# First rotation product of each attention unit ahead of its first score tile, and the projection stage's norm on ScalarE

### What is the reference?

```python
h = concat([x @ W + pe, txt], axis=1)
h = h + attention(layernorm(h))     # 8 heads of 16, relative positions with rel_shift, softmax
h = h + expert_ffn(layernorm(h))    # top-2 routing over 8 experts, hidden width 512

def _layernorm(x, axis=-1, eps=1e-05):
    m = jnp.mean(x, axis=axis, keepdims=True)
    v = jnp.var(x, axis=axis, keepdims=True)
    return (x - m) / jnp.sqrt(v + eps)
```

### What does the change do?

`R0` is put ahead of `S0` in the order of each unit that prepares another one (it stood behind `S0`). In the projection, VectorE no longer writes the normed rows; it computes `off = -mean * rstd` for each row, and ScalarE computes `xn = rstd * h1 + off` in four activations of 128x128.

```diff
 PLAN = {
-    0: "R0", 2: "R1", 5: "M0", 6: "PRE", 7: "R2 PRE", 9: "PRE X0",
+    2: "R1", 5: "M0", 6: "PRE", 7: "R2 PRE", 9: "PRE X0",
...
 def unit_order(extra):
 
-    maxima, steps = iter(MAXIMA), []
+    maxima, steps = iter(MAXIMA), [("R", 0)]
     for n in range(STEPS):
         steps.append(("S", n))
...
-        var, std, rstd = ([sb(f"{n}2_{k}", [P, TC]) for k in range(NC)] for n in ("var", "std", "rstd"))
+        var, std, rstd, off = ([sb(f"{n}2_{k}", [P, TC]) for k in range(NC)] for n in ("var", "std", "rstd", "off"))
+        s_off = sem("off")
...
             def _(act):
                 def turn(r, k, nth, has):
                     after = (k + 1) % NC
+                    if has(0):
+                        act.wait_ge(s_off, r + 1)
+                        for t in range(TC):
+                            ins = act.activation(xn[k][:, t, :], h1[k][:, t, :], ACT.Identity, bias=off[k][:, t:t + 1],
+                                                 scale=rstd[k][:, t:t + 1])
+                        ins.then_inc(s_xn, 1)
                     if has(1):
                         act.wait_ge(s_var, r + 2)
                         act.activation(std[after][:, :], var[after][:, :], ACT.Sqrt).then_inc(s_std, 1)
...
                     if has(0):
                         dve.wait_ge(s_std, r + 1)
                         step(dve.reciprocal(rstd[k][:, :], std[k][:, :]))
-                        for t in range(TC):
-                            ins = dve.tensor_scalar(xn[k][:, t, :], h1[k][:, t, :], mv[k][:, t, 0:1],
-                                                    rstd[k][:, t:t + 1], ALU.subtract, ALU.mult)
-                        ins.then_inc(s_xn, 1)
+                        dve.scalar_tensor_tensor(off[k][:, :], mv[k][:, :, 0], -1.0, rstd[k][:, :], ALU.mult,
+                                                 ALU.mult).then_inc(s_off, 1)
```

### What does the profiler show before the change?

One profiled execution on the slowest core, in us unless ns is written; L12 is line 12 of the kernel. 1 busy time (PEld: TensorE's weight loads), 2 busy tenths in 40 slices (PEclk: granted clock), 3 DMA queues, 4 the chain that ended last, 5 costly groups with the idle time before them and its releaser, 6 DMA issues. The chain is left out here.

```text
span 4301.5 us, 93287 instructions
## 1 busy us (share of the span) xinstructions
PE 3868.7 (90%) x32414; PEld 2271.7 (53%) x32415; DVE 2712.8 (63%) x4755; ACT 1987.9 (46%) x3520; POOL 760.5 (18%) x778
## 2 busy tenths in 40 slices
PE   3999999999999999999999999999999999740698
PEld 2555545554555455555555455545554555440697
DVE  3666666666666666666666666666666666470243
ACT  1455545554555455544455455545554555320354
POOL 1111111111111111111111111111111111117444
PEclk8899999999999999999999999999999999865899
DMA  3011111110111111101110111101111000365321
GB/s 125 23 35 37 32 31 32 38 32 25 35 37 32 30 35 39 32 21 33 35 37 22 33 35 37 32 27 31 37 32 29 22 22 20 107 222 183 98 82 51
DMA packets 163881, 203.54 MB, mean 47 GB/s; under 512 B 35152, under 2 KB 125903, under 8 KB 162396
## 3 DMA queue, kind: packets, MB, share of 16 engines
q1 hardware_dynamic: 153612, 170.18, 13.5%
q0 software_dynamic: 9808, 27.37, 1.8%
HBM read 127.44 MB, written 85.46 MB: 49 GB/s over the span
## 5 line engine op out<-in xcount | busy, mean ns | idle before, releaser
L929 ACT ACTIVATE pt<-score 128x512 f32<-128x512 f32 x2304 | 1366.0, 597 | 1301.2 <-PE score L600 1281.3
L600 PE MATMUL score<-xh,kt 128*128 128x512 f16 (+9 forms) x7552 | 1829.2, 298 | 35.8 <-DMA xh<-nmh 29.8
L993 DVE TENSOR_REDUCE part_max<-pre 128x1 f32<-128x512 f32 x2304 | 1521.7, 687 | 385.5 <-PE pre L663 297.7
L600 PE MATMUL score<-xl,kt 128*128 128x512 f16 (+9 forms) x3776 | 1110.7, 297 | 0.0
L600 PEld LDWEIGHTS score<-xh,kt 128*128 128x128 f16 x7552 | 715.0, 97 | 465.6 <-DMA xh<-nmh 71.4
L663 PE MATMUL pre<-kt,xh 126*128 126x512 f16 (+10 forms) x4288 | 869.0, 284 | 22.6 <-ACT xh L887 12.3
L663 PEld LDWEIGHTS pre<-kt,xh 126*128 126x128 f16 (+1 forms) x4288 | 368.3, 106 | 419.0 <-DVE part_max L993 161.9
L610 PE MATMUL o_bank<-pt,vo 128*32 128x512 f32 x4608 | 534.2, 596 | 0.0
L1102 POOL TENSOR_TENSOR dgl<-dt,dgh 128x387 f16<-128x387 f32 x256 | 229.6, 897 | 1439.3 <-ACT dgh L891 1439.3
L1099 POOL TENSOR_TENSOR af<-ta,tb 128x512 f32<-128x512 f32 x192 | 243.1, 1267 | 1344.6 <-DVE tb L970 1316.7
L600 PEld LDWEIGHTS score<-xl,kt 128*128 128x128 f16 x3776 | 370.2, 98 | 205.8 <-issue 38.8
(11 more groups left out here) (224 smaller groups left out, 3795.7 us busy)
## 6 DMA issues: line engine op xcount, KB each, us to landing
kt<-k_parts SPq DMA_DIRECT2D x192, 96.0 KB, 3.0
routed_rows<-in_blank SPq DMA_DIRECT2D x64, 225.8 KB, 3.1
ex_rows<-routed_rows SPq DMA_DIRECT2D x56, 258.0 KB, 2.8
vo<-v_rows SPq DMA_DIRECT2D x64, 192.0 KB, 2.4
v_rows<-valsc SPq DMA_DIRECT2D x21, 512.0 KB
q<-q_parts SPq DMA_DIRECT2D x64, 96.0 KB, 2.1
xh<-q_parts SPq DMA_DIRECT2D x128, 48.0 KB, 2.9
xl<-q_parts SPq DMA_DIRECT2D x128, 48.0 KB, 2.2
```

What stands on the lines that cost most here:

```text
L600: ins = pe.matmul(out[:, x - lo:y - lo], w, r, start=(i == 0), stop=(i == len(passes) - 1))
L929: act.activation(pt[:, TC * (m // TC % TURNS) + m % TC, :], score[m % 3][:, :], ACT.Exp).then_inc(s_exp, 1)
L993: dve.tensor_reduce(part_max[:, n:n + 1], pre[PLACE[n] % 2][:, :], AX.X, ALU.max).then_inc(s_max, 1)
```

### What were the times without the change?

| what | value |
|---|---|
| time, median of 3 runs | 4303.94 us (4303.39 to 4304.16) |
| the profiled execution's own time, and its span | 4303.27 us, 4301.5 us |
| mean granted TensorE clock | 0.955 of full speed |
| busy share of the span | PE 90%, DVE 63%, ACT 46%, POOL 18% |
| PE idle before `score` for `xh<-nmh`, 100 to 3750 us | 29.8 us in 57 waits |
| projection: first and last reciprocal of a round (24 rounds) | 3732.8 and 3820.5 us |
| projection, 3755 to 3775 us: DVE and ACT busy, of 20.00 us | 18.08 us, 4.56 us |
| projection, 3775 to 3800 us: PE and DVE busy, of 25.00 us; granted clock | 21.63 us, 21.52 us; 0.70 |
| projection, 3755 to 3775 us: DMA share and rate | 0.78, 270 GB/s |

### Did it help?

New time over old: 0.997, so close to no change.

The kernel after takes 4290.23 us (median of 7 runs, 4285.85 to 4294.99), against 4303.94 us before (7 runs, 4302.76 to 4305.42). The ratio is 0.997, with a 95% interval of 0.9961 to 0.998: 13.7 us less. The profiled execution of after is the slowest of its seven (4294.99 us), and its span is 8.2 us shorter than that of before.

A forecast was written before the change was run, and what follows sets the result against it. The prediction took TensorE to set the pace in attention and VectorE in the projection. From 4304 us it took off 23 us for the units and 8 us for the projection, nothing after batch_end: 4273 us, range 4260 to 4290.

The forecast's parts named there:

- The attention units: Attention: R0 (0.43 us) fills S0's wait for the maxima, 0.40 us in each of 57 units, 23 us less.
- After `batch_end`: Attention: R0 waits for the last copy, S0 about 0.6 us later; R1's 5.78 us wait absorbs it, nothing for seven.
- The projection: Projection: VectorE sets the pace and loses 1.11 us of norm a round; 8 us less.
- the loop which remains: Projection: ScalarE's norm 1.63 us plus 1.50 us to the copy's end, 3.1 to 3.2 us against a 3.81 us round.
- only half of the gain: Projection: half of 0.65 x 23 us taken, 8 us, for rounds at slower TensorE clock and DMA share 0.78.
- ScalarE's own row of work: Projection, in the way to the other side: ScalarE's longer loop, with DMA, makes each round 0.8 us longer, 18 us.
- DMA's rate: Projection, in the way to the other side: DMA, with ScalarE's longer loop, adds 0.8 us a round, 18 us.
- the forecast's way to the other side: S0 comes late all the same, units win nothing; projection rounds 0.8 us longer, 18 us: 4322 us; slower 0.03.
- TensorE's clock: Projection: some rounds go by a slower TensorE clock, one reason for taking half the gain; no size of its own.

The follow-up runs named there:

- the order alone: R0 ahead of S0 in each unit, the projection's norm left on VectorE, against the kernel before: 4283.22 us against 4303.0 us, ratio 0.9948.
- the stores apart: Whole change, logits read one turn later, residual rows' store on its own semaphore and issued earlier, against the kernel before: 4271.45 us against 4303.6 us.

### Why was the prediction wrong: one half held, the other changed sign?

The kernel was forecast at 4273 us, between 4260 and 4290, as the sum of 23 us won in the attention stage and 8 us in the projection. It took 4290.23 us, 13.7 less than before where 31 were forecast.

The main cause is that the norm's result comes later on ScalarE, and that other instructions stand behind it in fixed orders and on a shared semaphore: VectorE then waits for the router logits (34.6 us instead of 8.8) and for a store, ScalarE waits for VectorE (24.4 us), and the projection takes 97.7 us instead of 87.7.

**The attention units: held, the size in part by luck.** The argument was that R0, 0.43 us of TensorE, fits into the time in which S0 waits for the DMA of the maxima, at about 0.40 us for each of 57 units, 23 us. With this part alone in the kernel the time fell by 19.8 us (4283.22 against 4303.0 us), and between the first and last copy of the maxima the trace of the whole change shows 21.7 us less. S0 starts 3.18 us after the PV groups, where it was 3.17; only R0 is gone from behind it. But the units are not alike, and the sum of 23 us came out by two differences that nearly cancel. A plain unit gains 0.54 us, more than R0's own time. The fourth interval of five sequences loses 0.5 to 1.0 us instead, since S0 waits there 5.2 us for the DMA of the maxima, where it was 1.9.

**After `batch_end`: held.** The argument was that R0's new wait for the last copy is absorbed by R1's wait for VectorE. R0 waits 15.0 us there over seven sequences, and R1's wait fell from 37.4 to 25.7 us. The seven intervals add up to 529.7 us before and 530.5 us after.

**The projection: failed, and it is the step that made the forecast wrong.** It was forecast at 8 us less, on the argument that VectorE sets the pace (18.08 of 20 us busy) and that the loop which remains, norm 1.63 us and 1.50 us to the end of the copy, takes 3.1 to 3.2 us. The terms themselves are right at the clock they were read at: the four activations take 1.65 us, the rest 1.3 to 1.5 us at 2.4 GHz (1.8 to 2.0 at 1.2 GHz). That only half of the gain was counted, for the slower clock and DMA, had its ground: in rounds at 1.2 GHz TensorE alone fills 4.16 to 4.18 us, and the four of them before took 4.22, so that little could be won there. The step that failed is that VectorE's freed time would shorten the round. With the norm alone moved the kernel took 4313.4 us against 4303.0, 10.4 us more, and the stage went from 87.7 to 96.6 us. Against the kernel with R0 moved and the norm left on VectorE, the stage was 7.6 us longer at nearly the same granted clock (97.7 us at 0.66, 90.1 at 0.69). The forecast took the busy time off VectorE and did not follow what else stands behind the norm in the fixed orders:

- VectorE reads the logits of a round right after the factors of the next one, ahead of its next residual sum. With the norm on VectorE, the 1.11 us of the norm lay in front of that read and covered TensorE's work for it. Now VectorE comes there early, while the transposes and, in TensorE's order, the output product of a later round and the logits product still wait for the previous norm. VectorE waited 34.6 us for logits (8.8 before), and ScalarE 24.4 us for the factors that come after them. The time that was taken off VectorE came back as waits.
- The rows of the residual and the normed rows are stored behind the norm and counted on one semaphore, and the next residual sum into that buffer waits for both. This hardly shows while the logits hold VectorE (2.7 us); with the logits read a turn later, after VectorE's next statistics, it was 13.6 us.

That these two places hold the stage is shown by taking both away. With the norm on ScalarE, the logits read one turn later, and the store of the residual rows counted apart and issued as soon as they are written, the kernel took 4271.45 us against 4303.6 us, and the stage 77.0 us instead of 97.7. Rounds wholly at 2.4 GHz then took 3.30 us, near the loop of 3.1 to 3.2 us that had been forecast, where the whole change had 4.28 and the kernel before 3.89. With the logits alone moved the kernel took 4285.48 us, 4.7 us under the whole change with overlapping intervals, so most of it came with the step of the stores. Which part of that step did it isn't separated. The norm on VectorE with the same move of the logits took 4280.67 us, with VectorE busy for 77.8 of 86.4 us and 3.68 us for a round at 2.4 GHz: there VectorE is the bound, and ScalarE's norm has something to win once the waits are gone. The stores apart were not tried with the norm on VectorE, but its trace leaves little for them: VectorE waited there 1.0 us for a store, once.

**Rivals.** ScalarE's own row of work is not the cause: it was busy for 53.1 of 97.7 us, and for 52.3 of 77.0 us with both waits gone. DMA's rate is not: 225 GB/s in the stage of 97.7 us, 288 GB/s in that of 77.0 us. So the forecast's way to the other side, rounds longer by ScalarE's own loop and DMA, had the sign of the projection and not the cause. TensorE's clock is not the cause of the loss, since rounds at either level are longer than before, 4.28 against 3.89 us at 2.4 GHz and 4.78 against 4.22 us at 1.2 GHz. It adds to the size. The granted clock was 0.78 in the stage before and 0.66 after, and 0.94 with both waits gone. It differed also where the stage had the same code (0.78 before, 0.69 with the order alone, where the stage took 2.4 us longer). As an estimate from that pair (2.4 us for 0.09), the fall to 0.66 is worth some 3 of the 10 us lost. How much of the 20.7 us between the stage at 97.7 and at 77.0 us is the clock and how much the waits isn't separated. That it is not the clock alone is seen in rounds wholly at 2.4 GHz, 4.28 against 3.30 us, and 4.35 with the logits alone moved.

The forecast gain from VectorE follows a rule that the Trainium skill states as well. Its page Perfetto Trace Analysis, section Optimizing Scalar/DVE Operations, says that when the vector engine is saturated, moving some work to the scalar engine may make sense. By that rule a gain was to be looked for, with VectorE busy for 76.9 of 87.7 us. The measurement went the other way, 10.4 us slower, until the waits behind the moved work were taken away.

**What stays open.** In the fourth interval of five sequences the DMA of the maxima releases S0 4.1 to 4.5 us after their copy instead of 3.05 us; why it comes later there isn't known. Whether the logits' place costs anything by itself, and more with the norm on ScalarE than on VectorE (4.7 us against 2.5 us), isn't settled, as the intervals overlap in both pairs. The kernel with the two rotation products one tile later, 18 us slower, was meant to show whether R0 pays only by filling the wait. It also moved the second rotation product up against the next product that writes its bank, whose weight loads and matmuls then waited 31.3 us in all, so that it settles nothing on this.

### What carries over to other kernels?

Filling a wait with independent work from behind it is worth the time of that work, once for each wait, if its inputs are ready: 0.43 us of work gave about 0.4 us in each of some 57 units. Moving work from a busy engine to an idle one is another matter: list first everything that stands behind the moved result in every engine's fixed order and on every shared semaphore, since the moved result comes later even when no engine is full. Here a move that takes 18 us of work off the busiest engine of the stage cost 10.4 us by itself. It was part of a gain of 32 us only after a read was put one turn later and one of two stores that shared a semaphore got its own and was issued earlier.

### What did the runs show of the hardware?

The small operation `var` on VectorE, 128x4 from SBUF to SBUF, took 0.17 us alone and up to 1.06 us when GpSimd's addition of 1.26 us had started just before it (in the kernel with the logits read later, GpSimd from 3751.26 to 3752.52, `var` from 3751.49 to 3752.55). In the traces of all eight kernels `var` took over 0.2 us 77 times. Each time it had started during such an addition, and it ended 0.02 to 0.03 us after it. How often depends on how the rounds fall: 6.0 us in 24 rounds before, 14.7 us with the logits read later, 5.8 us with the stores apart. The Trainium skill, page SBUF — State Buffer, section Who interferes with whom, says that a `tensor_scalar` in a two-port mode and a GpSimd instruction take a shared pair of ports for the whole instruction, and that whichever comes second is blocked fully. The trace agrees, as `var` ends 0.03 us after the addition does; in which mode `var` ran no trace shows.

TensorE's clock in this stage goes between its two levels several times (in the kernel before it was at 1.2 GHz from 3774.9 to 3788.6 us, at 2.4 to 3798.8 and at 1.2 again to 3812.5). It was granted at 0.94 in the densest form of the stage, where TensorE's matmuls were busy for 56.9 of 77.0 us, and at 0.66 where they were busy for 79.1 of 97.7 us, much of that at the lower level. The runs of the whole change spread over 9 us (4285.85 to 4294.99), those of before beside them over less than 3, and over 4.5 and 7.7 us in the two later comparisons.
